# The tile of row maxima widened from 8 to 128 columns ahead of its transposition

### What does this kernel compute?

```python
def _L0_xattn_ref(x, context, Wq, Wkv, Wout, bout):
    q = jnp.einsum('oc,bcn->bon', Wq, x)
    kv = jnp.einsum('oc,bcm->bom', Wkv, context)
    k, v = jnp.split(kv, 2, axis=1)
    q, k, v = (split_heads(q), split_heads(k), split_heads(v))
    sim = jnp.einsum('bhdi,bhdj->bhij', q, k)
    attn = jax.nn.softmax(sim, axis=-1)
    out = jnp.einsum('bhij,bhdj->bhid', attn, v)
    out = jnp.transpose(out, (0, 1, 3, 2)).reshape(b, HIDDEN, -1)
    return jnp.einsum('oc,bcn->bon', Wout, out) + bout[None, :, None]
...
    g = jnp.einsum('th,ih->ti', xf, gate_w) * gate_s
    u = jnp.einsum('th,ih->ti', xf, up_w) * up_s
    hdn = jax.nn.silu(g) * u
    out = jnp.einsum('ti,hi->th', hdn, down_w) * down_s
...
x = x + _L0_xattn_ref(_layernorm(x, axis=-1), ctx_2048, ...)
x = x + _L0_ffn_ref(_layernorm(x, axis=-1), ...)
```

### Which lines change?

`nmax` gets 128 columns for each block of queries in place of 8. GpSimd fills it with zeros once at the start, and VectorE's first reductions wait for that. VectorE still writes 8 columns of each block. The transposition now takes all 128 columns as its weights and writes 128 partitions of its PSUM bank in place of 8. ScalarE still reads the first 8.

```diff
-        nmax = sb("nmax", [P, 2, IT, H], F16)
+        nmax = sb("nmax", [P, 2, IT, P], F16)
...
                 for it in range(IT):
-                    last = nc.tensor.transpose(dst[0:H, it * P:(it + 1) * P], nmax[:, e.off % 2, it, :], ident16[:])
+                    last = nc.tensor.transpose(dst[:, it * P:(it + 1) * P], nmax[:, e.off % 2, it, :], ident16[:])
...
                 dve.wait_ge(done["mx"], count("mx", e, it))
+                if isinstance(e.g, int):
+                    dve.wait_ge(memset_done, 2)
...
             G.memset(g_hi[:, :, :, :, D:GW], 1.0)
+            G.memset(nmax[:], 0.0)
             G.memset(neg_half[:], -0.5).then_inc(memset_done, 1)
```

### Where does the old version spend its time?

One profiled execution on the slowest core, in us unless ns is written; L12 is line 12 of the kernel. 1 busy time (PEld: TensorE's weight loads), 2 busy tenths in 40 slices (PEclk: granted clock), 3 DMA queues, 4 the chain that ended last, 5 costly groups with the idle time before them and its releaser, 6 DMA issues.

```text
span 910.3 us, 32695 instructions
## 1 busy us (share of the span) xinstructions
PE 844.8 (93%) x12458; PEld 648.1 (71%) x12458; DVE 755.7 (83%) x1280; ACT 775.1 (85%) x1035; POOL 770.4 (85%) x585
## 2 busy tenths in 40 slices
PE   3478999999999999999999999999999999999875
PEld 3146677777777777777777777777777777777774
DVE  3778898898888888888888888888888889888553
ACT  3299999989999999999989999999999999998831
POOL 1159999999989999999999999999999999998880
PEclk9999999999999999999999999999999999999997
DMA  7443424443442444334334443343344433432100
GB/s 167 115 103 94 102 67 111 112 103 81 106 100 70 97 109 109 95 77 109 85 81 99 109 109 87 86 109 81 79 105 109 109 76 97 99 76 72 43 13 12
DMA packets 68134, 83.50 MB, mean 92 GB/s; under 512 B 13104, under 2 KB 39088, under 8 KB 68080
## 3 DMA queue, kind: packets, MB, share of 16 engines
q1 hardware_dynamic: 65632, 81.24, 36.3%
q10 hardware_dynamic: 2448, 1.51, 0.7%
HBM read 15.60 MB, written 4.19 MB: 22 GB/s over the span
## 4 chain that ended last, share of the span: by engine, by line
PE 70%; DVE 17%; issue 7%; ACT 3%; SPq 1%; ACTq 1%; DMA 1%; DVEq 0%; POOL 0%; POOLq 0%
PE duo L490 11%; PE duo L491 11%; PE duo L502 8%; PE duo L603 7%; PE duo L614 7%; PE duo L520 5%; PE duo L522 4%; PE duo L521 4%; PE duo L562 4%; DVE nmax L797 3%; DVE heads L813 3%; DVE late L881 3%; PE duo L541 2%; PE duo L556 2%; DVE duo L889 2%
## 5 line engine op out<-in xcount | busy, mean ns | idle before, releaser
L970 POOL TENSOR_TENSOR p_lo<-p_f,p_hi 128x1024 f16<-128x1024 f32 x256 | 540.8, 2134 | 73.5 <-ACT p_hi L636 73.5
L797 DVE TENSOR_REDUCE nmax<-duo 128x4 f16<-128x1024 f32 x256 | 304.2, 1220 | 55.8 <-PE duo L502 51.2
L661 ACT ACTIVATE p_f<-duo 128x1024 f32<-128x1024 f32 x256 | 255.1, 1026 | 29.4 <-PE duo L491 25.4
L636 ACT ACTIVATE p_hi<-p_f 128x1024 f16<-128x1024 f32 x256 | 262.0, 1047 | 2.9
L490 PE MATMUL duo<-xc,km 128*128 128x256 f16 x1024 | 238.8, 274 | 9.1 <-DVE nmax L797 4.2
L491 PE MATMUL duo<-xc,km 72*128 72x256 f16 x1024 | 238.3, 273 | 0.0
L520 PE MATMUL duo<-g_hi,p_hi 128*128 128x65 f16 x2048 | 198.8, 194 | 2.9 <-DVE late L902 1.7
L521 PE MATMUL duo<-g_lo,p_hi 128*128 128x64 f16 x2048 | 198.5, 192 | 0.0
L522 PE MATMUL duo<-g_hi,p_lo 128*128 128x65 f16 x2048 | 198.3, 193 | 0.0
L520 PEld LDWEIGHTS duo<-g_hi,p_hi 128*128 128x128 f16 x2048 | 186.3, 97 | 8.1 <-DVE late L902 1.9
L521 PEld LDWEIGHTS duo<-g_lo,p_hi 128*128 128x128 f16 x2048 | 186.3, 98 | 0.7
(11 more groups left out here) (93 smaller groups left out, 1327.0 us busy)
## 6 DMA issues: line engine op xcount, KB each, us to landing
km<-kk_hi SPq DMA_DIRECT2D x128, 256.0 KB, 3.7
km<-kk_lo SPq DMA_DIRECT2D x128, 128.0 KB, 3.6
xc<-stage SPq DMA_DIRECT2D x64, 128.0 KB, 2.7
x_in<-in_x_dram SPq DMA_DIRECT2D x32, 128.0 KB, 2.7
c_in<-in_ctx_dram SPq DMA_DIRECT2D x32, 128.0 KB, 2.1
xc<-stage SPq DMA_DIRECT2D x64, 64.0 KB, 2.5
x_pair<-in_x_dram SPq DMA_DIRECT2D x32, 128.0 KB, 3.7
out_dram<-late SPq DMA_DIRECT2D x32, 128.0 KB, 1.7
```

What stands on the lines that cost most here:

```text
L636: return nc.scalar.activation(o, i, ACT.Copy)
L661: nc.scalar.activation(p_f[:, e.off % 2, u].rearrange("p h n -> p (h n)"), in_bank("s", e, u), ACT.Exp).then_inc(done["exp"], 1)
L797: V.tensor_reduce(nmax[:, e.off % 2, it, 4 * odd:4 * odd + 4], in_bank("mx", e, it, odd).rearrange("p (h n) -> p h n", n=N), AX_X, ALU.max ...
L970: G.tensor_tensor(row(p_lo[:, e.off % 2, u]), row(p_f[:, e.off % 2, u]), row(p_hi[:, e.off % 2, u]), ALU.subtract).then_inc(done["p_lo"], 1)
```

### What were the times without the change?

| quantity | value |
| --- | --- |
| time, median of 3 runs | 911.92 us (911.34 to 915.8) |
| the profiled execution's own time | 912.12 us |
| its span in the profile | 910.3 us |
| PE, matmuls | 844.8 us busy, 93% of the span, 12458 instructions |
| PE, weight loads (PEld) | 648.1 us, 71% |
| DVE | 755.7 us, 83% |
| ACT | 775.1 us, 85% |
| POOL | 770.4 us, 85% |
| longest chain of waits, by engine | PE 70%, DVE 17%, issue 7%, ACT 3% |

### What was expected?

The prediction took TensorE to bound the steady part: 0.19 plus 0.09 us per pair, 32 x 0.28 = 9.0 us, counted at 80% as 7.2 us. From 911.92 us it forecast 904.8 us, between 901.0 and 911.0.

### Faster or slower?

The edit saved 0.56% of the run time.

Over ten runs each, the kernel after took 909.40 us (median, 906.47 to 910.48) and the kernel before 914.72 us (911.34 to 916.83). The ratio is 0.9944, with a 95% interval of 0.9925 to 0.9963: 5.3 us less by the medians.

A forecast was written before the change was run, and what follows sets the result against it.

The forecast's parts named there:

- TensorE sets the pace in the steady part: Steady part: TensorE matmuls busy 393.66 of 400 us, next engines with some 8% room, so savings must come from gaps between matmuls.
- The discount of 1.8 us: Whole steady part: only 80% of the 9.0 us saved counted, 7.2 us, as TensorE meets DVE and ACT a little earlier.
- The first transposition saves 0.19 us: Between attention matmuls, once per pair of batches: whole-array weights make 0.34 us from start to start 0.15 us.
- The second transposition: Behind matmuls on 64 rows, whose gap may stay: 0.21 us behind it should fall to about 0.12, 0.09 us saved.
- The sum of 7.2 us: Both transpositions over 32 pairs: 32 x 0.28 = 9.0 us, of which 80% counted.
- The fill, DVE's wait and the 120 idle partitions: Additions cost next to nothing: one POOL fill while TensorE awaits first loads, 120 partitions in a bank nobody else holds.
- The rival: At the transpositions: gaps stay, wider load adds 0.01 us to each of 128, about 914 us; no separate chance given.

### Why was the prediction right, and where it was off?

The main cause of the outcome: weights of 8 columns open a gap on TensorE on each side of the transposition, about 0.1 us ahead and 0.1 us behind, and weights of 128 columns don't. In the kernel before, 0.34 us passed from the attention matmul ahead of the first transposition of a pair of batches to the one behind it, in the kernel after 0.14. With the padded tile kept and only 8 columns transposed, the time was that of the kernel before (ratio 1.000, 0.998 to 1.0019, and 26.13 us per pair of batches against 25.92), so the columns alone make the gain. With 72 columns transposed the kernel ran like that with 128 (25.92 us per pair), so it is something that changes between 8 and 72 columns. Why is not shown as directly. The Trainium skill says in "TensorEngine Tiling (Array Packing)", section "Tiling Modes", that a change of how the array is divided drains it. The traces agree with that as the reason: the weight loads on both sides of the 8-column transposition are held back until their matmuls start, and the same 0.1 us stands in the kernel before where weights of 64 rows follow weights of 72 rows (0.21 us from start to start against 0.11).

Point by point:

- *TensorE sets the pace in the steady part, so what it saves arrives, less 20% for meeting other engines earlier.* The first half is right: the first transposition gave up 0.19 us, and the pair got shorter by 0.20 us. The discount of 1.8 us was not needed in general. That the forecast came as near as it did is partly luck: the discount covered 1.8 of the some 2.6 us by which the prediction overstated the second transposition.
- *The first transposition saves 0.19 us.* Right: 0.332 us from matmul to matmul across it before, 0.143 after (medians over 27 pairs).
- *The second transposition, between 64-row matmuls and the feed-forward matmuls, saves 0.09 us behind it, 2.9 us over 32 pairs.* This is the term of the sum that was mis-sized: it measured 0.01 us (0.21 before, 0.20 after). The feed-forward matmuls behind it were bound by another thing at the same moment. They wait for `xt_lo`, the low half of their input, which DVE finishes 1.82 us after the TensorE transposition that starts its chain, and they start 1.97 us after it in the kernel before and after alike. With ACT's step of that chain brought forward, the distance from transposition to feed-forward matmuls fell to 0.12 us with 128 columns and stayed 0.20 with 8. So the saving was there, and a wait of nearly the same length (0.08 us) hid it.
- *The sum of 7.2 us.* Measured 5.3 us by the medians (3.4 to 6.9 by the interval); the time of 909.4 us lies in the upper part of the stated range of 901.0 to 911.0. The steady part gives 4.29 / 21 x 32 = 6.5 us, and executions at the same mean granted clock are 6 to 7 us apart. The rest probably lies in the clock of the start, where the share granted from 60 to 120 us was 0.91 in some profiled executions and 1.00 in others, with either kind of transposition. Of the 4.6 us between 904.8 predicted and 909.4 measured, 2.8 are the base: the prediction counted from 911.92 us, the median of three runs, and over ten runs the kernel before has a median of 914.72. The other 1.8 are the gain.
- *The fill, DVE's wait and the 120 idle partitions cost next to nothing.* Right: with all of the first two and without the wide weights, the time didn't move. The 120 partitions can't be told apart from the wide weights that write them, but the pair got shorter by all that the first transposition gave, which leaves no room for a cost of theirs.
- *The rival, that transposing in float16 or the change of operands opens the gaps.* Refuted: the same float16 transposition of the same operands has none with 128 or 72 columns.

After the change the profile lists a wait of TensorE that was hardly there before: the scores' matmuls for `late`, a tile that DVE writes, 6.2 us in 22 waits, where the kernel before lists 0.9 us in one. In the pair around 512 us it isn't new time: from the first scores matmul of that block to the maxima behind it there are 2.46 us before (511.93 to 514.39) and 2.45 us after (512.87 to 515.32).

### What carries over to other kernels?

A small matmul or transposition in a dense stream is priced by the distance from the start of the one ahead to the start of the one behind, and not by its recorded length. Here a pair of transpositions with 8-column weights among weights of 128 columns cost about 0.2 us each time it came, nearly twice the 0.11 us of the instructions themselves. Padding the tile with zeros and transposing 72 or 128 columns of it took that away, and its fill cost nothing that could be measured (ratio 1.000 with the padded tile and 8 columns transposed). Which other narrow widths cost the same was not measured. Before a gap is counted as saved, look what else arrives at the instruction behind it: here one saving of two (0.09 us) was taken by a wait for another engine that ended at nearly the same moment, and that the list of waits has for hardly any pair. At the other place nothing else arrived, and the 0.19 us came through whole.

### What did the runs show of the hardware that was not expected?

- The load of 72 columns took longer (114 ns median) than that of 128 (98 ns), and that of 8 took 84 ns. The Trainium skill states in "TensorE: Matmul & The Clock Gate", section "Weight-path perf modes — Fast Weight Load (FWL) and DoubleRow", that the fast load is on when the number of weights is 128 and the type isn't FP32; the order of 72 and 128 agrees with it, as the weights here are float16. In this stream the longer load didn't show in the starts: 0.15 us across the transposition with 72 columns, 0.14 with 128.
- The gap ahead of narrow weights doesn't come on top of the one behind 64-row matmuls. At its old place behind the 64-row matmuls of the maxima, the second transposition started 0.54 us behind the first of them both with 8 columns (503.21 to 503.74 in the kernel before) and with 128 (504.36 to 504.90 in the kernel after). Moved among matmuls with weights of 128 rows and columns, the narrow one took 0.36 us from neighbour to neighbour and the wide one 0.17.
- Weights of 64 rows open a gap too, and weights of 72 rows don't: 0.21 us from a matmul of 72 rows to one of 64, and 0.11 between 128 and 72 rows, where the matmul ahead streams 256 columns each time.
